# Row attention in f32: the gated product on four row groups of TensorE, one VectorE transpose, and a new order of the engines

**Trace summary.** The page is one execution under the profiler, slowest core; times in us unless marked ns, Lnnn a source line. Parts: engine busy times, 40 slices in busy tenths (PEclk is TensorE's granted clock), DMA queues, the critical chain, the costliest instruction groups (busy, mean ns, idle before and its releaser), DMA issues.

```text
span 253.4 us, 11506 instructions
## 1 busy us (share of the span) xinstructions
PE 233.6 (92%) x4567; PEld 193.5 (76%) x4567; DVE 207.9 (82%) x473; ACT 204.5 (81%) x355; POOL 215.4 (85%) x364
## 2 busy tenths in 40 slices
PE   8757879999999999999999999989999998999791
PEld 4335657888888888887888888878888887878681
DVE  1737888999897888998899989878998987877880
ACT  2427997899988889888899999878898888898532
POOL 7155887999998999999999999979999997998571
PEclk9799999999999999999999999999999999999999
DMA  3930015334565655455555555555455563333654
GB/s 114 362 135 3 4 23 124 96 96 106 183 189 179 189 164 169 151 184 163 145 186 184 185 186 186 170 160 149 129 174 180 184 187 104 106 109 106 228 211 168
DMA packets 42629, 38.43 MB, mean 152 GB/s; under 512 B 34000, under 2 KB 34384, under 8 KB 42576
## 3 DMA queue, kind: packets, MB, share of 16 engines
q1 hardware_dynamic: 41856, 37.50, 47.0%
q10 hardware_dynamic: 720, 0.20, 0.3%
HBM read 16.97 MB, written 16.78 MB: 133 GB/s over the span
## 4 chain that ended last, share of the span: by engine, by line
PE 80%; DVE 6%; issue 4%; POOL 4%; DMA 2%; SPq 2%; ACT 1%; ACTq 0%; DVEq 0%; POOLq 0%
PE xT_ps L455 11%; PE vr_ps L551 10%; PE s_ps L514 8%; PE to_ps L535 6%; PE to_ps L481 6%; PE to_ps L536 5%; PE to_ps L537 5%; PE to_ps L484 5%; PE vr_ps L503 5%; PE vr_ps L501 5%; PE vr_ps L502 5%; PE to_ps L482 5%; PE stat_ps L465 3%; PE vr_ps L427 2%; DMA probT<-packed 2%
## 5 line engine op out<-in xcount | busy, mean ns | idle before, releaser
L277 POOL TENSOR_TENSOR X_lo<-X,X_hi 128x512 f16<-128x512 f32 x64 | 74.1, 1158 | 1.7 <-ACT X_hi L361 1.7
L620 DVE BATCH_NORM_STATS2 records<-xT_ps 128x6 f32<-128x512 f32 x64 | 44.3, 695 | 18.6 <-PE xT_ps L455 16.4
L381 ACT ACTIVATE V_hi<-vr_ps 128x512 f16<-128x512 f32 x64 | 38.9, 607 | 18.7 <-PE vr_ps L503 18.4
L311 POOL TENSOR_SCALAR resT<-u,o_scale,mean_var 128x512 f32<-128x512 f32 x64 | 50.0, 783 | 4.6 <-DVE u L711 1.8
L711 DVE SCALAR_TENSOR_TENSOR u<-to_ps,o_shift,X 128x512 f32<-128x512 f32 x64 | 46.7, 734 | 3.6 <-PE to_ps L537 3.4
L372 ACT ACTIVATE t<-to_ps,h_col,t_scale 128x512 f32<-128x512 f32 x64 | 49.1, 775 | 0.0
L535 PE MATMUL to_ps<-probT,V_hi 128*128 128x128 f16 x256 | 47.1, 220 | 1.9 <-DMA probT<-packed 1.5
L536 PE MATMUL to_ps<-probT,V_hi 128*128 128x128 f16 x256 | 46.6, 218 | 0.0
L537 PE MATMUL to_ps<-probT,V_lo 128*128 128x128 f16 x256 | 46.5, 218 | 0.0
L503 PE MATMUL vr_ps<-w_hi,X_lo 128*128 128x128 f16 x256 | 46.2, 219 | 0.0
L501 PE MATMUL vr_ps<-w_hi,X_hi 128*128 128x128 f16 x256 | 46.1, 219 | 0.0
(11 more groups left out here) (78 smaller groups left out, 485.0 us busy)
## 6 DMA issues: line engine op xcount, KB each, us to landing
x_tok<-in_x SPq DMA_DIRECT2D x32, 512.0 KB, 4.2
out_x<-res SPq DMA_DIRECT2D x32, 512.0 KB, 3.2
probT<-packed SPq DMA_DIRECT2D x120, 32.0 KB, 2.4
w_in<-in_L_conv_wq ACTq DMA_DIRECT2D x1, 64.0 KB, 3.7
w_in<-in_L_conv_wk ACTq DMA_DIRECT2D x1, 64.0 KB, 3.5
w_in<-in_L_conv_wv ACTq DMA_DIRECT2D x1, 64.0 KB, 3.0
b_in<-in_L_conv_bk ACTq DMA_DIRECT2D x1, 0.5 KB, 3.2
b_in<-in_L_conv_bv ACTq DMA_DIRECT2D x1, 0.5 KB, 2.9
```

Source lines behind the costliest of these rows:

```text
L277: nc.gpsimd.tensor_tensor(X_lo[:, n % HB, half(h)], X[:, n % XB, half(h)], X_hi[:, n % HB, half(h)], ALU.subtract).then_inc(Xlo_ready, 1)
L311: nc.gpsimd.tensor_scalar(by_row[:, rows], u[:, n % UB, half(h)].rearrange("p (h j q) -> p h j q", j=TILES, h=ROWS // 2), o_scale[:], mean ...
```

**Timings so far.**

| | us |
|---|---|
| median of 3 runs | 253.31 |
| range of the runs | 253.1 to 254.64 |
| the profiled execution | 255.09 |
| its span in the trace | 253.4 |
| TensorE busy | 233.6 (92%) |
| TensorE weight loads | 193.5 (76%) |
| VectorE busy | 207.9 (82%) |
| ScalarE busy | 204.5 (81%) |
| GpSimd busy | 215.4 (85%) |

**Reference program.**

```python
def _L0_conv_ref(x, wq, bq, wk, bk, wv, bv):
    q = jnp.einsum('bhwc,cf->bhwf', x, wq) + bq
    k = jnp.einsum('bhwc,cf->bhwf', x, wk) + bk
    v = jnp.einsum('bhwc,cf->bhwf', x, wv) + bv
    attn = jnp.einsum('bhwc,bhvc->bhwv', k, q)
    attn = jax.nn.softmax(attn, axis=-1)
    out = jnp.einsum('bhwv,bhvc->bhwc', attn, v)
    return out * x

def _gn(v, G=32, eps=1e-05):
    B_, H_, W_, C_ = v.shape
    g = v.reshape(B_, H_, W_, G, C_ // G)
    m = jnp.mean(g, axis=(1, 2, 4), keepdims=True)
    s = jnp.var(g, axis=(1, 2, 4), keepdims=True)
    return ((g - m) / jnp.sqrt(s + eps)).reshape(v.shape)

x = x + _L0_conv_ref(_gn(x), wq, bq, wk, bk, wv, bv)
```

**Modification.** V is kept as one f32 tile, and the probabilities stay in f32: one VectorE transpose of 32x32 blocks per image, and no packing, no placing DMAs, no diagonal tile. The gated product is 32 f32 products an image, each with 32 partitions of contraction (one of the four row groups of the array), 128 columns of V as weights and 32 moving columns. The four row groups write to four PSUM banks. X_hi and X_lo are stored in another order of tokens, so that a tile holds rows of all quarters of the image; the score product reads accordingly. The statistics product is one 128x48 product and no longer four strips. The PSUM map is new: t, statistics and scores share four banks with o, in halves of a bank. The order of all engines is written out anew: o follows one image behind the scores, the output transpose two images behind.

```diff
-PS = 2.0 ** 14
-VS = 2.0 ** -21
-OS = XS * WS * VS * PS
+OS = XS * WS
...
+def by_quarter(part):
+
+    return part.rearrange("p (k q w) -> p q k w", q=QUADS, w=ROW)
+
+
+def in_tiles(image, h):
+
+    return image.rearrange("p (q k w) -> p q k w", q=QUADS, w=ROW)[:, :, h * HT:(h + 1) * HT]
...
-        V_hi = sb("V_hi", [P, VB, TILES, C], F16)
-        V_lo = sb("V_lo", [P, VB, TILES, C], F16)
+        V = sb("V", [P, VB, TILES, C])
...
-        prob_pair = sb("prob_pair", [P, SB, TILES, ROW, 2], F16)
-        packed = sb("packed", [P, PC, TILES, ROW], U32)
-        probT = sb("probT", [P, PB, TILES, P], U32)
+        probT = sb("probT", [P, PB, TILES, ROW])
...
-        to_ps = [ps(f"to_ps{n}", [P, 512]) for n in range(2)]
         vr_ps = [ps(f"vr_ps{n}", [P, 512]) for n in range(2)]
-        stat_ps = ps("stat_ps", [P, 512])
-        s_ps = ps("s_ps", [P, 512])
+
+
+        banks = ps("banks", [P, QUADS, 512])
+        t_ps = [banks[:, n] for n in range(2)]
+        stat_ps, s_ps = banks[:, 2, 0:256], banks[:, 3, 0:256]
+        o_ps = banks[:, :, 256:512]
...
-            def place(n):
-                if not real(n) or not placed_by_dma(n):
-                    return
-                sp.wait_ge(PT_ready, done(n))
-
-                wait(sp, o_ready, done(n - PB, 2))
-                if n == 0:
-                    sp.wait_ge(probT_zeroed, 1)
-                for q in range(QUADS):
-                    part = slice(q * ROW, (q + 1) * ROW)
-                    sp.dma_start(probT[part, n % PB, :, q * ROW:(q + 1) * ROW],
-                                 packed[part, n % PC]).then_inc(PT_placed[n % PB], 16)
...
+                pool.wait_ge(Xhi_ready[h], done(n))
+
+                wait(pool, vps_ready[h], done(n - HB))
+                nc.gpsimd.tensor_tensor(by_quarter(X_lo[:, n % HB, half(h)]), in_tiles(X[:, n % XB], h),
+                                        by_quarter(X_hi[:, n % HB, half(h)]), ALU.subtract).then_inc(Xlo_ready[h], 1)
...
+            for i in range(3, 31):
+                o_shifted(i - 3)
+                x_low(i, 0)
+                x_low(i, 1)
+                std(i - 1)
+                result(i - 3, 1)
+                rstd(i + 1)
+                shift(i + 1)
                 result(i - 3, 0)
-                probabilities(i)
...
-                nc.scalar.copy(X_hi[:, n % HB, half(h)], X[:, n % XB, half(h)]).then_inc(Xhi_ready, 1)
+                wait(act, vps_ready[h], done(n - HB))
+                nc.scalar.copy(by_quarter(X_hi[:, n % HB, half(h)]), in_tiles(X[:, n % XB], h)).then_inc(Xhi_ready[h], 1)
...
+            def v_out(n, h):
+                act.wait_ge(vps_ready[h], done(n))
+
+                wait(act, o_ready, done(n - VB))
+                nc.scalar.copy(V[:, n % VB, tiles(h)].rearrange("p n c -> p (n c)"), vr_ps[h][:]).then_inc(V_ready[h], 1)
...
-            def p_high(n):
-                if not real(n):
-                    return
-                act.wait_ge(prob_ready, done(n))
-
-                wait(act, PT_ready, done(n - SB))
-                nc.scalar.copy(prob_pair[:, n % SB, :, :, 0], prob[:, n % SB]).then_inc(Phi_ready, 1)
...
+            for i in range(2, 30):
+                t_out(i + 1, 0)
+                exponent(i)
+                t_out(i + 1, 1)
+                v_out(i, 1)
                 x_out(i + 2)
-                exponent(i)
-                t_out(i + 1, 0)
-                result_out(i - 4, 0)
+                v_out(i, 0)
+                x_high(i + 2, 0)
+                x_high(i + 2, 1)
+                result_out(i - 2, 1)
+                result_out(i - 2, 0)
...
-                wait(pe, meanvar_done, done(n - 1))
-                for q in range(QUADS):
-                    part = slice(q * ROW, (q + 1) * ROW)
-                    mm = nc.tensor.matmul(stat_ps[part, 0:GC * STATS], samegroup[:, part],
-                                          spread[:, n % XB].rearrange("p j k -> p (j k)"),
-                                          start=True, stop=True)
-                mm.then_inc(stat_ready, 1)
+
+                if 0 < n < 4:
+                    pe.wait_ge(meanvar_done, done(n - 1))
+                nc.tensor.matmul(stat_ps[:, 0:GC * STATS], samegroup[:], spread[:, n % XB].rearrange("p j k -> p (j k)"),
+                                 start=True, stop=True).then_inc(stat_ready, 1)
...
             def scores(n):
-                if not real(n):
-                    return
-                wait(pe, centred_done, done(n - 1))
-                pe.wait_ge(t_ready, done(n, 2))
+                for h in range(2):
+                    pe.wait_ge(t_ready[h], done(n))
+
+                if n == 1:
+                    pe.wait_ge(centred_done, done(n - 1))
+                elif n > 1:
+                    pe.wait_ge(u_ready[0], done(n - 2))
+                    pe.wait_ge(u_ready[1], done(n - 2))
                 for k in range(TILES):
                     for q in range(QUADS):
-                        row = slice((k * QUADS + q) * ROW, (k * QUADS + q + 1) * ROW)
                         mm = nc.tensor.matmul(s_ps[q * ROW:(q + 1) * ROW, k * ROW:(k + 1) * ROW],
-                                              t[:, n % TB, row], X[:, n % XB, row], start=True, stop=True)
+                                              t[:, n % TB, (k * QUADS + q) * ROW:(k * QUADS + q + 1) * ROW],
+                                              X[:, n % XB, (q * TILES + k) * ROW:(q * TILES + k + 1) * ROW],
+                                              start=True, stop=True)
                 mm.then_inc(s_ready, 1)
 
-            def o_product(n, h):
-                if not real(n):
-                    return
-                if placed_by_dma(n):
-                    pe.wait_ge(PT_placed[n % PB], QUADS * 16 * (n // PB + 1))
-                else:
-                    pe.wait_ge(PT_ready, done(n))
-                pe.wait_ge(Vlo_ready, done(n, 2, h))
-
-                if real(n + 3):
-                    pe.wait_ge(t_ready, done(n + 3, 2, h))
-                else:
-                    pe.wait_ge(u_ready, done(n - 1, 2, h))
-                pairs = probT[:, n % PB].bitcast(F16).rearrange("p n (w e) -> p n w e", e=2)
-                for k in range(HT):
-                    tile = h * HT + k
-                    to = to_ps[h][:, k * P:(k + 1) * P]
-                    nc.tensor.matmul(to, V_hi[:, n % VB, tile, :], pairs[:, tile, :, 0], start=True, stop=False)
-                    nc.tensor.matmul(to, V_hi[:, n % VB, tile, :], pairs[:, tile, :, 1], start=False, stop=False)
-                    mm = nc.tensor.matmul(to, V_lo[:, n % VB, tile, :], pairs[:, tile, :, 0], start=False, stop=True)
+            def o_product(n):
+
+                pe.wait_ge(PT_ready, done(n))
+                for h in range(2):
+                    pe.wait_ge(V_ready[h], done(n))
+
+                if n < 29:
+                    pe.wait_ge(meanvar_done, done(n + 3))
+                    pe.wait_ge(centred_done, done(n + 1))
+                    pe.wait_ge(t_ready[0], done(n + 2))
+                    pe.wait_ge(t_ready[1], done(n + 2))
+                elif n == 29:
+                    pe.wait_ge(centred_done, done(n + 1))
+                    pe.wait_ge(t_ready[0], done(n + 2))
+                    pe.wait_ge(t_ready[1], done(n + 2))
+                elif n == 30:
+                    pe.wait_ge(centred_done, done(n + 1))
+                elif n > 30:
+                    pe.wait_ge(u_ready[0], done(n - 1))
+                    pe.wait_ge(u_ready[1], done(n - 1))
+                for k in range(TILES):
+                    for q in range(QUADS):
+                        part = slice(q * ROW, (q + 1) * ROW)
+                        mm = nc.tensor.matmul(o_ps[:, q, k * ROW:(k + 1) * ROW], V[part, n % VB, k, :],
+                                              probT[part, n % PB, k, :], start=True, stop=True)
                 mm.then_inc(o_ready, 1)
...
+            for i in range(2, 29):
                 scores(i)
                 t_product(i + 1, 0)
-                transpose_out(i - 4, 0)
+                statistics(i + 2)
                 t_product(i + 1, 1)
+                v_product(i, 1)
+                v_product(i, 0)
+                o_product(i - 1)
+                transpose_out(i - 2, 1)
                 transpose_in(i + 3, 0)
-                transpose_out(i - 4, 1)
+                transpose_in(i + 3, 1)
+                transpose_out(i - 2, 0)
+            scores(29)
...
-            def v_low(n, h):
-                if not real(n):
-                    return
-                dve.wait_ge(Vhi_ready, done(n, 2, h))
-                nc.vector.scalar_tensor_tensor(
-                    V_lo[:, n % VB, tiles(h)].rearrange("p n c -> p (n c)"), vr_ps[h][:], VS,
-                    V_hi[:, n % VB, tiles(h)].rearrange("p n c -> p (n c)"), ALU.mult,
-                    ALU.subtract).then_inc(Vlo_ready, 1)
...
+            def probabilities(n):
```

(295 more changed lines are left out.)

243 lines of the change are left out of this document (69 added, 174 removed).

**Effect.** Change in run time: +14.5%.

The changed kernel took 292.45 us as the median of four runs (288.53 to 298.93), against 253.34 before, 39 us longer. The ratio by the two fast runs alone (288.53 and 291.55 us), compared with the fast runs of before, is 1.145, interval 1.134 to 1.155. The four runs lie 10 us apart, those of before 1.5. The profiled execution is the longest of the four: 298.93 us, with a span of 297.2 and a mean granted clock of 0.91, where the other three had 0.915 to 0.944.

What follows compares the result with a forecast made beforehand. TensorE was taken to bound the kernel before; after, 6.0 us an image on it and waits between engines all near 6 us gave a 6.5 us period. 22.7 us ahead, 201.5 for 31 periods and about 14 behind: 238 us, range 226 to 250.

Steps and rivals of the forecast that it cites:

- a period of 6.5 us: From one image's scores to the next: engines all near 6 us plus waits of some tenths; 31 periods, 201.5 us.
- TensorE bounds the kernel: Before the change: the same statistics product returns after 6.88 us, and the chain of waits hardly leaves TensorE.
- The gated product was put at 0.9 us: On TensorE per image: 32 f32 products, four at a time, eight rounds at 0.11 us each, replacing 24 pieces of 1.32 us.
- TensorE's forecast sum of 6.0 us an image: TensorE's 6.6 us an image before, with the gated product at 0.9 us and statistics at about 0.1.
- The loop that I added up: Scores through row maximum, exponential, probabilities, transpose and both gates to the next scores, which share banks: about 5.7 us.
- The strongest way to the slower side: Row groups don't overlap: 32 products take 3.5 us, period 8.6, time about 304 us; slower as a whole had chance 0.12.
- The ends: Time outside the 31 periods: 22.7 us ahead of the first scores, about 14 behind the last, where 17.4 stood before.

**Why the prediction was wrong.**

The forecast was 238 us, from a period of 6.5 us; the kernel took 292.45 us against 253.34 before. The main cause is the gated product in f32 on row groups. It costs TensorE 1.92 us an image where 24 f16 pieces (a piece is one weight load with its matmul) cost 1.32, which makes the full-clock period 7.41 us against 6.88; and its 128 instructions an image, in a stream with transfers beside it, let TensorE run out of instructions, after which the clock falls. With 24 f16 products on the full array in its place, and the new order kept, the kernel took 263.44 us. Taken apart over the 31 periods from the first scores to the last in the profiled execution, 43.8 us longer than before: 31 x 0.53 = 16 us from the full-clock period, 31 x 0.97 = 30 us from stops and low clock, and -3 us from the ends.

- That TensorE bounds the kernel was right, before and after. In the undisturbed stretches of the changed kernel the chain never leaves it.
- The gated product was put at 0.9 us: wrong by a factor of 2, and this is the step that turns the forecast. The forecast took eight rounds of 0.11 us for 32 products in four groups. The overlap was right: with the same row group eight times in a row a piece took 0.111 us, with the groups in turn 0.027. The price of a piece came out right too, but by luck: the 0.11 was that of a transpose with 128 moving columns, the products have 32, and a piece of the score product, also four at once, takes 0.69 / 64 = 0.011 where one of the gated product takes 0.027. The number of pieces was wrong. An f32 product is two pieces, 64 an image, 16 rounds of 0.11 = 1.77 us, of the 1.92 measured. The profile before had it in plain sight: the score product, 32 f32 products an image, stood there with x2048 for 32 images, 64 an image, while the f32 transposes stood with x256, one piece each. I priced a product by a transpose. The Trainium skill, page "TensorE: Matmul & The Clock Gate", Part 3 (Packing small matmuls), gives 3.07 times for four row groups with 512 columns; here, with 32 columns, the runs gave 0.111 / 0.027 = 4.1.
- The rest of TensorE's forecast sum of 6.0 us an image was nearly right: the statistics took 0.15 (0.1 was forecast), and the four transposes behind the product took 0.59 and not 0.44. The sum was 6.0 with 0.9 for the product; 1.0 more for that and 0.2 for these make 7.2 of the 7.4, and no wait stands on the chain.
- The period of 6.5 us would have been missed even with a cheap product. With V and probabilities in f16 and one pass for each product (the one-pass kernel), the product took 0.37 us and the period was 7.17; with 24 full-array products it was 7.18. The loop that I added up ran from scores through VectorE to the gates. The one that bound the one-pass kernel ran through GpSimd, where the gate's shift column stood behind two passes of 0.76 us. With the column written ahead of these passes, the period fell from 7.17 to 6.73 us and the time from 260.82 to 248.21. In the kernel with full-array products the chain ran another way, from the gates through the moments of a later image (two passes, 1.22 us) and VectorE's small spread pass (0.69) to the statistics; that loop was in no sum either, and wasn't tested apart.
- The supply of instructions beside the data transfers wasn't in the forecast. TensorE's instruction records went from 9,486 to 11,639, and the product runs through 128 of them in 1.9 us. TensorE gets them 256 at a time, in 16 KB packets that go through the same DMA engines as a load and a store of 512 KB. With those transfers left out and every instruction of TensorE kept, the steady part had no stop, the clock stayed at 1.00 in it, and the time was 268.29 us: 24 of the 39 us come from here (22 by the mean of the runs of 288.53 and 291.55 us). The product alone isn't enough for a stop, nor is it needed: the kernel before had two of 1.0 us in its score product, the one-pass kernel eight. The Trainium skill, page "Runtime: NRT & Kernel Launch", section Instruction fetch mechanics, has the 16 KiB blocks of 256 instructions, as the trace does, and calls the cost of crossing a block "mostly hidden". The measurement decides: crossings in this kernel cost up to 2.3 us of standstill, and then some microseconds at 1.2 GHz.
- That the clock falls because of the stops is read from two things: it fell right behind each of the seven stops inside the product, and never in the steady part of the run without stops. Not every stop does it: the kernel before and the one-pass kernel stood still for up to 1.0 and 2.3 us, and their clock stayed up until the last 1 and 9 us; in the kernel with full-array products one stop of four had a fall behind it, the longest (2.6 us). Nor is a stop needed: with one row group at a time TensorE was busy 98% of the span, and its clock was at the lower level for a part of nearly every image. What the f32 row-group products have to do with the fall beside the stops wasn't tested. An estimate for the profiled execution: its nine stops ahead of the last scores add up to 13 us from start to start, and 34 us at half the clock lose up to 17, together the 30 above. How the 24 us divide was not measured. How the fetch is held up behind the data is open too: the later starts of the fetches (2.1 us behind the block change in the median, against 0.8 without the transfers) show that it is, not where it waits.
- The strongest way to the slower side was named as row groups that don't overlap, with 304 us. The time came near it, by luck and another way: they overlap.
- The ends came within 1 us together because two misses cancel: 21.1 us ahead of the first scores (22.7 forecast), 16.2 behind the last (14 forecast).

**What to carry to other kernels.**

Count the instruction records of a kind of product in the profile, and take the price from a record of the same kind and shape: an f32 product is two where an f32 transpose is one, a record cost 0.011 us in the score product and 0.027 in the gated one, both four at once, and on four row groups of 32 partitions the f32 product cost five times the one-pass f16 product (1.92 against 0.37 us). When a change adds short instructions to a dense stream, look at how many the engine gets through in the time of a fetch, and at what data transfers run then; a gap with "issue" as its reason, at a fixed place in blocks of 256 instructions, is that. And when an order is written anew, add up the loops through every engine that a wait names, the small columns too: one of 0.17 us held the period of the one-pass kernel.

**What was not expected of the hardware.**

- A stop of 0.9 to 2.3 us inside the f32 row-group products was followed by 3.4 to 6.8 us at the granted clock 0.50, seven times in one execution; in the kernel before there was no such stretch between 14 and 252 us. Stops of the same length in the one-pass kernel had none behind them.
- In none of the kernels did TensorE go on past a block change of its instructions sooner than 2.2 us after the start of the 16 KB packet that brought the block.
- Four row groups in turn: 0.027 us for a piece at the full clock, against 0.111 with one group at a time; in that run the 64 pieces of one image took 8.64 us, part of it at the lower clock, and the mean granted clock was 0.72 although TensorE was busy 98% of the span.
- VectorE's small spread pass (128x48) had a median of 0.21 us before and of 1.00 us in the one-pass kernel, where it stood beside GpSimd's X_lo pass; it ended at 159.78 us, X_lo at 159.71, and in 24 of its 32 passes in this kernel it ended within 0.07 us behind an X_lo pass. It had 0.21 us where GpSimd was idle, and beside a resT pass already running in the kernel before. That GpSimd's X_lo held it is likely from this, and was not tested apart.
